# A graph layer over 50,000 nodes: when the first node tiles are loaded, where their first results wait, and the order of work at the handover from edges to nodes

## The chip, the cores and the metric

The kernel runs on one core of a Trainium2 chip. The metric is the device time of one execution in microseconds; lower is better. Before the change it was 1519.27 us, the median of three runs (1517.34 to 1519.79).

## The reference

`x` is 50000 x 512 in fp32; `src` and `dst` are 12,500 edges, sorted by `dst`; `w` is 512 x 1024.

```python
h = maximum(layernorm(x), 0)
summed = segment_sum(h[src], dst)                  # one row for each node
mean = summed / maximum(in_degree, 1)
out = x + relu(concat([h, mean], -1) @ w.T)
```

## The kernel before, in words

Work is in tiles of 128 rows. There are two stages.

**Edge stage**, 98 tiles of 128 edges, loop body six tiles. For tile k, GpSimd gathers `x[src]` into one of six slots of `xe`; VectorE takes the statistics; ScalarE writes the normalised rows `he` (three slots, line 653); TensorE turns them (line 1210); VectorE sums runs of equal `dst` by a scan into `agg` (line 1005). ScalarE rounds `agg` to the high part `op_hi` (line 667), VectorE takes the rest `op_lo` (line 1017), and TensorE multiplies both by the second half of the weights: twelve matmuls of 512 columns into `ps_a` (lines 1174 to 1177, called product k below). ScalarE divides by the degree into `a_out` (three slots, line 680) and SyncE stores it to the scratch tensor `edge_rows` (line 337). TensorE may start product k only when line 680 has read product k-2, and line 680 may write a slot of `a_out` only when the store of three tiles earlier has landed.

**Node stage**, 391 tiles in groups of three, loop body six groups. SyncE loads a group twice: as rows into `xn`, which lies over the list of targets `d_all` (line 323, called row load), and transposed into `x_turned` (line 331, turned load), 768 KB each. TensorE spreads the means over partitions (line 1195, at the head of each group, needs the statistics of line 867), VectorE subtracts them into `ps_c` (line 923), ScalarE takes the high part `h_hi` (line 630) and VectorE the rest `h_lo` (line 934), and TensorE makes the node products, twelve matmuls each, into three buffers `ps_y` in turn. VectorE then adds the edge part (line 1114): it multiplies the gathered row of `edge_rows` (GpSimd, line 540, six slots of `xe` again) by a scale, adds `ps_y`, and writes a slot of `a_out`. ScalarE applies the ReLU (line 720), GpSimd adds `x` (line 551), and SyncE stores the group.

Each engine runs its own list in the written order. For the first node tiles, the waits that matter are these. Node product k+3 waits for the edge part of tile k, since it reuses its buffer. The edge part of tile 0 waits for its gathered row, and the gathers of nodes wait until every tile of `edge_rows` is stored. The edge part of tile k+3 waits for the addition of tile k. In the last twelve or so edge tiles the loops already carry the statistics, the centring and the first high and low parts of node group 0, at places given by the number of tiles left. The row loads of groups 0 to 4 are issued right behind the stores of edge tiles 84 to 88, the turned loads of groups 0 to 2 behind those of tiles 84 to 86 (lines 344 to 351).

Of the kernel before, what the change touches and what calls it, by code (L numbers as in the profile page):

```python
# [16 lines left out]
def build(nc, x, xt, src, dst, wt, out):  # L17
# [37 lines left out]
    with ctx:  # L55
# [68 lines left out]
        y = a_out  # L124

# [91 lines left out]
        n_product = sem("n_product")  # L217
        n_y = sem("n_y")
# [3 lines left out]
        CHAIN = 6  # L222

# [63 lines left out]
        def _(sp):  # L287
# [46 lines left out]
            def store_edges(it, k):  # L334

                sp.wait_ge(e_out, it * EB + k + 1)
                sp.dma_start(a_tiles[:, bass.ds(it * EB + k, 1), :],
                             a_out[:, k % 3:k % 3 + 1, :]).then_inc(e_stored[k % 3], 16)
                if k == 1 and (not isinstance(it, int) or (it + 2) * EB < TE):

                    if not is_first(it):
                        sp.wait_ge(targets_loaded, it * 16)
                    load_targets(it + 2, 1, targets_loaded)
                if isinstance(it, int) and EAHEAD <= it * EB + k < EAHEAD + XR - 1:

                    load_group(0, it * EB + k - EAHEAD)
                    if it * EB + k - EAHEAD < 3:
                        load_turned(0, it * EB + k - EAHEAD)


            EAHEAD = (TE - 2 * EB - 2) // EB * EB
            loop(sp, TE, EB, store_edges, 2 * EB + 2)
# [31 lines left out]
        def _(pool):  # L384
# [171 lines left out]
            for k in range(3):  # L556
                gather_waits(0, k)
                gather_nodes(0, k)

            def node_step(it, k):  # L560
                if k % U == 0:
                    copy_slots(it, k + U)
                gather_waits(it, k + 3)
                if not (is_first(it) and k == 0):
                    add_x(it, k - 1)
                gather_nodes(it, k + 3)
# [6 lines left out]
        def _(act):  # L573
# [117 lines left out]
            def edge_step(it, k):  # L691
                e_norm(it, k + 3)
                if not (is_first(it) and k == 0):
                    e_scale(it, k - 1)
                e_high(it, k + 2)
                if k % 2 == 1:
                    e_sqrt(it, (k + 5) // 2)
                if is_first(it) and 1 <= k <= FC:
                    w_high(FC + k - 1)
                left = e_left(it, k)  # L700
                if left == 7:
                    n_moments(0, 0)
                elif left == 5:
                    n_sqrt(0, 0)
                elif left == 4:
                    n_moments(0, 1)
                elif left == 3:
                    n_high(0, 0)
                elif left == 2:
                    n_sqrt(0, 1)  # L710
# [11 lines left out]

            def node_step(it, k):

                if not (is_first(it) and k == 0):
                    n_relu_step(it, k - 1)
                if k % U == 0:
                    n_moments(it, k // U + 2)
                    n_high(it, k // U + 1)
                if k % U == U - 1:  # L730
                    n_sqrt(it, k // U + 2)

# [5 lines left out]
        def _(dve):  # L738
# [361 lines left out]
            def n_edge_part(it, k):  # L1100
# [5 lines left out]
                dve.wait_ge(n_product, it * NB + k + 1)  # L1106
# [5 lines left out]
                else:  # L1112
# [3 lines left out]
                                               in1=ps_y[k % 3][0:rows, :], op0=ALU.mult, op1=ALU.add).then_inc(n_y, 1)  # L1116
# [3 lines left out]
            def node_step(it, k):  # L1120
# [6 lines left out]
                if not (is_first(it) and k == 0):  # L1127
                    n_edge_part(it, k - 1)
# [9 lines left out]
                if k % U == 1:  # L1138
                    n_low(it, k // U + 1)
                if k % U == U - 1:  # L1140
# [8 lines left out]
        def _(pe):  # L1149
# [88 lines left out]
            def node_step(it, k):  # L1238
# [8 lines left out]
                if not (is_first(it) and k < 3):  # L1247
# [29 lines left out]
```

## Time and profile before

| | before |
|---|---|
| median of three runs | 1519.27 us |
| profiled execution, its own time | 1521.4 us |
| its span, first to last instruction | 1519.5 us |
| TensorE busy | 1469.5 us (97%) |
| VectorE busy | 1340.9 us (88%) |
| ScalarE busy | 909.1 us (60%) |
| GpSimd busy | 1163.1 us (77%) |
| mean granted TensorE clock | 0.997 |
| moved by the transfer engines, slices of the node stage | 271 to 293 GB/s, but for the first and the last |
| a gather of the edge stage, example | issued at 303.04, its tile's statistics at 310.71 |

The durations come from one profiled execution. TensorE's busy time is modelled at the ends of its matmuls. The edge stage fills the first 356 us of the span, the node stage the rest.

### The profile page before, as it was taken

The numbers are of one execution on the slowest core, as the hardware profiler recorded it, in microseconds if no ns is written. First come the engines' busy times: TensorE is split into PE (matmuls) and PEld (weight loads), VectorE is DVE, ScalarE is ACT, GpSimd is POOL, SyncE is SP. The second block draws the span as 40 slices with busy tenths as digits, with TensorE's granted clock in tenths as the row PEclk, the third lists the DMA queues.
The fourth block names the chain that finished last, engine by engine and source line by source line (L and its number), as shares of the span: only waits on it lengthen the run. The fifth ranks groups of instructions, "written<-read, shape, count | busy, mean of one in ns | idle before, by whom it ended". The sixth has DMA issues, their size and how long they took to land.

```text
span 1519.5 us, 29442 instructions
## 1 busy us (share of the span) xinstructions
PE 1469.5 (97%) x6660; PEld 1171.8 (77%) x6660; DVE 1340.9 (88%) x3199; ACT 909.1 (60%) x1786; POOL 1163.1 (77%) x1220
## 2 busy tenths in 40 slices
PE   4999999988999999999999999999999999999997
PEld 3788888867888787777777777777777877777775
DVE  6999999977888888888888888888888888888885
ACT  3666666655655665665666566556656656656663
POOL 5677777744887888888888887888888788788886
PEclk9999999999999999999999999999999999999999
DMA  5676767784888787878878887877887788788773
GB/s 164 177 187 186 184 183 183 183 277 143 280 293 289 283 286 290 289 281 283 290 283 290 287 289 284 286 282 285 291 289 287 286 288 291 271 293 292 284 272 128
DMA packets 116510, 390.95 MB, mean 257 GB/s; under 512 B 34848, under 2 KB 35268, under 8 KB 116232
## 3 DMA queue, kind: packets, MB, share of 16 engines
q1 hardware_dynamic: 74056, 341.59, 62.7%
q0 software_dynamic: 42432, 49.12, 13.4%
q8 instruction: 8, 0.13, 0.0%
q14 instruction: 14, 0.11, 0.0%
HBM read 341.71 MB, written 128.39 MB: 309 GB/s over the span
## 4 chain that ended last, share of the span: by engine, by line
issue 28%; PE 27%; ACT 21%; DVE 19%; DVEq 3%; DMA 2%; ACTq 0%; POOL 0%; POOLq 0%; SPq 0%
ACT h_hi L630 11%; PE ps_a L1174 6%; PE ps_a L1175 6%; PE ps_a L1177 6%; DVE a_out L1114 6%; ACT n_turn L595 5%; PE ps_h L1210 2%; PE ps_h L1174 2%; PE ps_h L1175 2%; PE ps_h L1177 2%; ACT n_turn L599 2%; ACT n_sum L597 2%; DVE n_small L896 1%; DVE ps_a L900 1%; DMA edge_rows<-a_out 1%
## 5 line engine op out<-in xcount | busy, mean ns | idle before, releaser
L551 POOL TENSOR_TENSOR d_all<-d_all,a_out 128x512 f32<-128x512 f32 x391 | 505.2, 1292 | 157.1 <-ACT a_out L720 139.7
L720 ACT ACTIVATE a_out<-a_out,n_small 128x512 f32<-128x512 f32 x391 | 281.4, 720 | 441.6 <-DVE a_out L1114 441.6
L540 POOL DMA_INDIRECT xe<-edge_rows,node_idx x391 | 398.2, 1018 | 67.5 <-issue 32.7
L1174 PE MATMUL ps_h<-w_hi,h_hi 128*128 128x512 f32 x1044 | 424.1, 406 | 0.0
L1175 PE MATMUL ps_h<-w_lo,h_hi 128*128 128x512 f32 x1044 | 412.7, 395 | 0.0
L934 DVE SCALAR_TENSOR_TENSOR h_lo<-ps_c,h_hi 128x1536 fp32r<-128x1536 f32 x131 | 228.9, 1748 | 68.8 <-ACT h_hi L630 68.8
L1177 PE MATMUL ps_h<-w_hi,h_lo 128*128 128x512 f32 x1044 | 285.8, 395 | 0.0
L1177 PEld LDWEIGHTS ps_h<-w_hi,h_lo 128*128 128x128 f32 x1044 | 195.8, 188 | 48.4
L923 DVE TENSOR_TENSOR ps_c<-x_turned,ps_m 128x1536 f32<-128x1536 f32 x131 | 228.5, 1745 | 2.0 <-issue 2.0
L1175 PEld LDWEIGHTS ps_h<-w_lo,h_hi 128*128 128x128 f32 x1044 | 196.8, 189 | 42.2
L1174 PEld LDWEIGHTS ps_h<-w_hi,h_hi 128*128 128x128 f32 x1044 | 196.7, 188 | 41.1
L1174 PE MATMUL ps_a<-w_hi,h_hi 128*128 128x512 f32 x520 | 205.7, 396 | 0.0
L1175 PE MATMUL ps_a<-w_lo,h_hi 128*128 128x512 f32 x520 | 205.1, 394 | 0.0
L1114 DVE SCALAR_TENSOR_TENSOR a_out<-xe,n_small,ps_h 128x512 f32<-128x512 f32 (+1 forms) x261 | 188.7, 723 | 10.2 <-PE ps_h L1177 5.3
L630 ACT ACTIVATE h_hi<-ps_c 128x1536 fp32r<-128x1536 f32 x131 | 187.4, 1430 | 0.9 <-DVE ps_c L923 0.9
L858 DVE BATCH_NORM_STATS2 n_bn<-d_all 128x6 f32<-128x512 f32 (+1 forms) x261 | 179.0, 686 | 0.0
L1174 PE MATMUL ps_a<-w_hi,op_hi 128*128 128x512 f32 x392 | 163.8, 418 | 10.0 <-ACT a_out L680 6.5
L1005 DVE TENSOR_TENSOR_SCAN agg<-goes_on,agg,ps_h 128x128 f32<-128x128 f32 x388 | 163.9, 462 | 1.3
L1175 PE MATMUL ps_a<-w_lo,op_hi 128*128 128x512 f32 x392 | 155.8, 397 | 0.0
L1177 PE MATMUL ps_a<-w_hi,h_lo 128*128 128x512 f32 x520 | 142.6, 395 | 0.0
L667 ACT ACTIVATE op_hi<-agg 128x512 fp32r<-128x512 f32 x98 | 61.9, 632 | 118.9 <-DVE agg L1005 118.9
L455 POOL DMA_INDIRECT xe<-x,edge_idx x92 | 97.5, 1059 | 40.3 <-issue 38.7
(103 smaller groups left out, 1984.5 us busy)
## 6 DMA issues: line engine op xcount, KB each, us to landing
d_all<-x SPq DMA_DIRECT2D x130, 768.0 KB, 4.5
x_turned<-xt SPq DMA_DIRECT2D x130, 768.0 KB
out<-d_all SPq DMA_DIRECT2D x130, 768.0 KB, 3.7
edge_rows<-a_out SPq DMA_DIRECT2D x98, 256.0 KB, 3.8
xe<-edge_rows,node_idx POOLq DMA_INDIRECT x391, 2.8
d_all<-sorted_dst SPq DMA_DIRECT2D x16, 384.0 KB, 4.7
w_rows<-wt SPq DMA_DIRECT2D x2, 1024.0 KB, 7.4
xe<-x,edge_idx POOLq DMA_INDIRECT x92, 5.1
```

What stands on the lines that cost most here:

```text
L540: pool.indirect_dma_start(gathered[0:rows, r, :], None, a_dram, bass.IndirectOffsetOnAxis(node_idx[0:rows, (k // U) % 3, k % U:k % U + 1], 0),
L551: nc.gpsimd.tensor_tensor(place, place, y[0:rows, n_place(k), :], ALU.add).then_inc(n_added, 1)
L630: nc.scalar.activation(h_hi[:, g % 2, :, 0:u * rows], ps_c[:, :, 0:u * rows], ACT.Relu).then_inc(n_hi, 1)
L720: nc.scalar.activation(y[0:rows, n_place(k), :], y[0:rows, n_place(k), :], ACT.Relu, scale=n_small[0:rows, (k // U) % 3, 4, k % U:k % U + ...
L858: nc.vector.bn_stats(n_bn[0:rows, g % 3, u, :], xn[0:rows, g, u, :]).then_inc(n_stats, 1)
L923: nc.vector.tensor_tensor(ps_c[:, :, 0:u * rows], x_turned[:, g % 3, :, 0:u * rows], means, ALU.subtract).then_inc(n_centered, 1)
L934: nc.vector.scalar_tensor_tensor(out=h_lo[:, g % 2, :, 0:u * rows], in0=ps_c[:, :, 0:u * rows], scalar=0.0, in1=h_hi[:, g % 2, :, 0:u * ro ...
L1005: scanned = nc.vector.tensor_tensor_scan(agg[:, k % 3, c, :], goes_on[:, k % 2, :], ps_h[k % 2][:, c * P:(c + 1) * P], 0.0 if first else a ...
L1114: nc.vector.scalar_tensor_tensor(out=y[0:rows, n_place(k), :], in0=gathered[0:rows, k % 6, :], scalar=n_small[0:rows, (k // U) % 3, 5, k % ...
L1174: nc.tensor.matmul(ps[0:rows, :], hi[:, c, 0:rows], w_hi[:, w0 + c, :], start=(c == 0), stop=False)
L1175: nc.tensor.matmul(ps[0:rows, :], hi[:, c, 0:rows], w_lo[:, w0 + c, :], start=False, stop=False)
L1177: last = nc.tensor.matmul(ps[0:rows, :], lo[:, c, 0:rows], w_hi[:, w0 + c, :], start=False, stop=(c == FC - 1))
```

## The change

There are four edits. (1) SyncE issues the row loads of groups 0 to 4 behind the stores of edge tiles 60, 66, 72, 78 and 84, one in each loop body, and the turned loads of groups 0 to 2 behind those of tiles 63, 69 and 75. (2) ScalarE copies the first three node products from PSUM into `stash`, which is the memory of `he`; the products 3 to 5 wait for these copies and no longer for the edge parts 0 to 2, and these edge parts read the stash. (3) On VectorE the edge parts 0 to 4 stand later, by the table `LATE_PARTS`; ScalarE's ReLUs follow it, and ScalarE's line 680 for edge tile 95 stands before the high part of tile 97 instead of behind the high part of node group 0. (4) GpSimd copies the indices of three groups and issues six gathers before its first addition, and three more between the first three.

```diff
+        stash = he
+        LATE_PARTS = {U: (0,), U + 1: (1, 2), U + 2: (3, 4)}
@@ SyncE, store_edges
-                if isinstance(it, int) and EAHEAD <= it * EB + k < EAHEAD + XR - 1:
-                    load_group(0, it * EB + k - EAHEAD)
-                    if it * EB + k - EAHEAD < 3:
-                        load_turned(0, it * EB + k - EAHEAD)
-            EAHEAD = (TE - 2 * EB - 2) // EB * EB
-            loop(sp, TE, EB, store_edges, 2 * EB + 2)
+                if isinstance(it, int) and it >= EAHEAD:
+                    s = it - EAHEAD
+                    if k == 0 and s < XR - 1:
+                        load_group(0, s)
+                    elif k == EB // 2 and s < 3:
+                        load_turned(0, s)
+            EAHEAD = (TE - 6 * EB - 2) // EB
+            loop(sp, TE, EB, store_edges, 6 * EB + 2)
@@ GpSimd
             copy_slots(0, 0)
-            for k in range(3):
+            copy_slots(0, U)
+            copy_slots(0, 2 * U)
+            for k in range(2 * U):
                 gather_waits(0, k)
                 gather_nodes(0, k)
+            for k in range(U):
+                gather_waits(0, k + 2 * U)
+                gather_nodes(0, k + 2 * U)
+                add_x(0, k)
             def node_step(it, k):
+                if is_first(it) and k < 2 * U:
+                    if k > U:
+                        add_x(it, k - 1)
+                    return
@@ ScalarE, edge_step
+                left = e_left(it, k)
                 e_norm(it, k + 3)
-                if not (is_first(it) and k == 0):
+                if not (is_first(it) and k == 0) and left != 2:
                     e_scale(it, k - 1)
+                if left == 3:
+                    e_scale(it, k)
@@ ScalarE, node stage
+            def n_stash(k):
+                act.wait_ge(n_product, k + 1)
+                nc.scalar.activation(stash[:, k, :], ps_y[k][:, :], ACT.Copy).then_inc(n_stashed, 1)
             def node_step(it, k):
-                if not (is_first(it) and k == 0):
+                lead = is_first(it) and k < 2 * U
+                if not lead:
                     n_relu_step(it, k - 1)
...
+                if lead and k < U:
+                    n_stash(k)
+                elif lead:
+                    for done in LATE_PARTS[k]:
+                        n_relu_step(0, done)
@@ VectorE, n_edge_part and node_step
+                if early:
+                    dve.wait_ge(n_stashed, k + 1)
+                else:
+                    dve.wait_ge(n_product, it * NB + k + 1)
...
+                                               in1=stash[:, k, :] if early else ps_y[k % 3][0:rows, :],
...
+                lead = is_first(it) and k < 2 * U
+                if not lead:
                     n_edge_part(it, k - 1)
...
+                if lead and k >= U:
+                    for done in LATE_PARTS[k]:
+                        n_edge_part(0, done)
@@ TensorE, node_step
+                if is_first(it) and 3 <= k < 6:
+                    pe.wait_ge(n_stashed, k - 3 + 1)
+                elif not (is_first(it) and k < 3):
                     pe.wait_ge(n_y, it * NB + (k - 3 + 1))
```

Line numbers of the changed kernel are shifted: its line 694 is 680 of before, 681 is 667, 644 is 630, 629 is 615, 742 is the new copy, 1144 is 1114, 961 is 934, 950 is 923, 885 is 858.

ScalarE, at the end of the edge stage, from the moments of node group 1 to the last two edge tiles. Before:

```order
110 L602 ACTIVATE n_mv<-n_sum 128x1
111 L680 ACTIVATE a_out<-ps_a,rdeg_col 128x512
112 L667 ACTIVATE op_hi<-agg 128x512
113 L630 ACTIVATE h_hi<-ps_c 128x1536
114 L680 ACTIVATE a_out<-ps_a,rdeg_col 128x512
115 L615 ACTIVATE n_small<-n_mv,eps 128x3
116 L680 ACTIVATE a_out<-ps_a,rdeg_col 128x512 x2
```

The same place in the changed kernel:

```order
110 L616 ACTIVATE n_mv<-n_sum 128x1
111 L694 ACTIVATE a_out<-ps_a,rdeg_col 128x512 x2
112 L681 ACTIVATE op_hi<-agg 128x512
113 L644 ACTIVATE h_hi<-ps_c 128x1536
114 L629 ACTIVATE n_small<-n_mv,eps 128x3
115 L694 ACTIVATE a_out<-ps_a,rdeg_col 128x512 x2
```

The `a_out` of edge tile 95 (row 114 above) now stands in row 111, ahead of `op_hi` and `h_hi`.

VectorE, at the start of the node stage, from the statistics of tile 6 (`n_bn`) to the second centring (`ps_c`) behind it. Before (the rows with `n_small` and `ps_a` are a group's scale):

```order
351 L858 BN_STATS n_bn<-d_all 128x6
352 L1114 SCALAR_TENSOR_TENSOR a_out<-xe,n_small,ps_h 128x512
353 L858 BN_STATS n_bn<-d_all 128x6
354 L934 SCALAR_TENSOR_TENSOR h_lo<-ps_c,h_hi 128x1536
355 L878 RECIPROCAL ps_a<-n_small 128x3
356 L867 BN_AGGR n_mv<-n_bn 128x2 x2
357 L1114 SCALAR_TENSOR_TENSOR a_out<-xe,n_small,ps_h 128x512
```

The changed kernel from the same statistics, and then from the second centring on:

```order
351 L885 BN_STATS n_bn<-d_all 128x6 x2
352 L961 SCALAR_TENSOR_TENSOR h_lo<-ps_c,h_hi 128x1536
353 L905 RECIPROCAL ps_a<-n_small 128x3
354 L894 BN_AGGR n_mv<-n_bn 128x2 x2
```

```order
361 L950 TENSOR_TENSOR ps_c<-x_turned,ps_m 128x1536
362 L885 BN_STATS n_bn<-d_all 128x6
363 L1144 SCALAR_TENSOR_TENSOR a_out<-xe,n_small,he 128x512
364 L885 BN_STATS n_bn<-d_all 128x6
365 L961 SCALAR_TENSOR_TENSOR h_lo<-ps_c,h_hi 128x1536
366 L1144 SCALAR_TENSOR_TENSOR a_out<-xe,n_small,he 128x512 x2
367 L905 RECIPROCAL ps_a<-n_small 128x3
368 L894 BN_AGGR n_mv<-n_bn 128x2 x2
369 L1144 SCALAR_TENSOR_TENSOR a_out<-xe,n_small,ps_h 128x512 x2
```

The first edge part (`a_out<-xe,...`), which stood ahead of the low part of group 1 and the statistics of group 2, now stands behind the centring of group 2; the parts 1 and 2 stand behind the low part of group 2, and 3 and 4 ahead of the scale of group 2.

## Rows read from the trace of the kernel before

**Rows 1.** Page, part 1: busy us (share of the span) and instructions by engine.

```profile
PE 1469.5 (97%) x6660; PEld 1171.8 (77%) x6660; DVE 1340.9 (88%) x3199; ACT 909.1 (60%) x1786; POOL 1163.1 (77%) x1220
```

**Rows 2.** Windows: us, PE, PEld, DVE, ACT, POOL busy (x); PEclk; DMA share; GB/s.

```profile
240.00:280.00 40.00, 40.00 (x201) 32.72 (x200) 39.63 (x136) 25.27 (x44) 29.39 (x38) 1.00 0.74 181
...
360.00:380.00 20.00, 17.10 (x71) 13.53 (x70) 14.89 (x31) 8.40 (x18) 16.08 (x17) 0.91 0.52 186
```

**Rows 3.** Timeline, TensorE, 305 to 390: start, us, instruction [idle before it <-releaser].

```profile
308.38 0.48 PE L1174 MATMUL ps_a<-w_hi,op_hi 128*128 128x512 f32 x1
...
311.61 0.48 PE L1174 MATMUL ps_a<-w_hi,op_hi 128*128 128x512 f32 x1
...
328.12 0.47 PE L1174 MATMUL ps_a<-w_hi,op_hi 128*128 128x512 f32 x1 [3.33 <-ACT a_out L680]
...
334.72 0.47 PE L1174 MATMUL ps_a<-w_hi,op_hi 128*128 128x512 f32 x1 [3.13 <-ACT a_out L680]
...
352.69 0.47 PE L1174 MATMUL ps_a<-w_hi,op_hi 128*128 128x512 f32 x1 [1.40 <-issue]
...
355.56 0.49 PE L1195 MATMUL ps_m<-ident,n_mv 128*128 128x128 f32 x3
...
367.34 0.90 PE L1195 MATMUL ps_m<-ident,n_mv 128*128 128x128 f32 x3 [2.90 <-DVE n_mv L867]
...
368.47 0.63 PE L1175 MATMUL ps_h<-w_lo,h_hi 128*128 128x512 f32 x1
...
377.63 0.49 PE L1195 MATMUL ps_m<-ident,n_mv 128*128 128x128 f32 x3
...
386.36 0.49 PE L1195 MATMUL ps_m<-ident,n_mv 128*128 128x128 f32 x3
```

**Rows 4.** Timeline, ScalarE, 330 to 375.

```profile
333.89 0.69 ACT L680 ACTIVATE a_out<-ps_a,rdeg_col 128x512 f32<-128x512 f32 x1 [4.69 <-DMA edge_rows<-a_out]
...
350.04 0.63 ACT L667 ACTIVATE op_hi<-agg 128x512 fp32r<-128x512 f32 x1 [2.01 <-DVE agg L1005]
...
351.91 0.68 ACT L680 ACTIVATE a_out<-ps_a,rdeg_col 128x512 f32<-128x512 f32 x1
...
370.43 0.61 ACT L595 ACTIVATE n_turn<-d_all 128x512 f32<-128x512 f32 x1
...
372.36 1.44 ACT L630 ACTIVATE h_hi<-ps_c 128x1536 fp32r<-128x1536 f32 x1
```

**Rows 5.** Timeline, VectorE, 315 to 372.

```profile
316.00 0.69 DVE L945 BATCH_NORM_STATS2 e_bn<-xe 128x6 f32<-128x512 f32 x1 [2.19 <-DMA xe<-x,edge_idx]
...
335.13 0.69 DVE L1017 TENSOR_TENSOR op_lo<-agg,op_hi 128x512 fp32r<-128x512 f32 x1 [3.50 <-ACT op_hi L667]
...
350.70 0.69 DVE L1017 TENSOR_TENSOR op_lo<-agg,op_hi 128x512 fp32r<-128x512 f32 x1 [0.70 <-ACT op_hi L667]
...
364.06 0.75 DVE L1114 SCALAR_TENSOR_TENSOR a_out<-xe,n_small,ps_h 128x512 f32<-128x512 f32 x1 [4.28 <-DMA xe<-edge_rows,node_idx]
...
365.33 1.74 DVE L934 SCALAR_TENSOR_TENSOR h_lo<-ps_c,h_hi 128x1536 fp32r<-128x1536 f32 x1
...
369.68 1.75 DVE L923 TENSOR_TENSOR ps_c<-x_turned,ps_m 128x1536 f32<-128x1536 f32 x1
```

**Rows 6.** Transfers: issues, KB, median us to landing, 60 to 300, then 304 to 335; line 337's landing.

```profile
d_all<-sorted_dst SPq DMA_DIRECT2D x13, 384.0 KB, 4.5
xe<-x,edge_idx POOLq DMA_INDIRECT x76, 5.1
...
d_all<-x SPq DMA_DIRECT2D x5, 768.0 KB, 16.0
...
DMA to landing us min/median/max: 2.0/3.8/18.2
```

**Rows 7.** Timeline, GpSimd, 358 to 370.

```profile
359.86 1.09 POOL L540 DMA_INDIRECT xe<-edge_rows,node_idx  x1 [0.83 <-POOL node_idx L520]
...
365.72 1.27 POOL L551 TENSOR_TENSOR d_all<-d_all,a_out 128x512 f32<-128x512 f32 x1
```

More of the change, by code:

```diff
@@ L217, in build @@
         n_product = sem("n_product")
+        n_stashed = sem("n_stashed")
         n_y = sem("n_y")
@@ L563, in node_step @@
                 gather_waits(it, k + 3)
-                if not (is_first(it) and k == 0):
-                    add_x(it, k - 1)
+                add_x(it, k - 1)
                 gather_nodes(it, k + 3)
@@ L699, in edge_step @@
                     w_high(FC + k - 1)
-                left = e_left(it, k)
                 if left == 7:
@@ L721, in n_relu_step @@
                                      scale=n_small[0:rows, (k // U) % 3, 4, k % U:k % U + 1]).then_inc(n_relu, 1)
+            def n_stash(k):
+                act.wait_ge(n_product, k + 1)
+                nc.scalar.activation(stash[:, k, :], ps_y[k][:, :], ACT.Copy).then_inc(n_stashed, 1)
             def node_step(it, k):
-                if not (is_first(it) and k == 0):
+                lead = is_first(it) and k < 2 * U
+                if not lead:
                     n_relu_step(it, k - 1)
@@ L1104, in n_edge_part @@
                 rows = n_rows(it, k)
-                dve.wait_ge(n_product, it * NB + k + 1)
+                if early:
+                    dve.wait_ge(n_stashed, k + 1)
+                else:
+                    dve.wait_ge(n_product, it * NB + k + 1)
                 dve.wait_ge(n_scale, it * XR + k // U + 1)
@@ L1115, in n_edge_part @@
                                                scalar=n_small[0:rows, (k // U) % 3, 5, k % U:k % U + 1],
-                                               in1=ps_y[k % 3][0:rows, :], op0=ALU.mult, op1=ALU.add).then_inc(n_y, 1)
+                                               in1=stash[:, k, :] if early else ps_y[k % 3][0:rows, :],
+                                               op0=ALU.mult, op1=ALU.add).then_inc(n_y, 1)
             dve.wait_ge(mask_set, 2)
@@ L1126, in node_step @@
                     n_aggr_step(it, k // U + 2)
-                if not (is_first(it) and k == 0):
+                lead = is_first(it) and k < 2 * U
+                if not lead:
                     n_edge_part(it, k - 1)
@@ L1246, in node_step @@
                     pe.wait_ge(e_out, TE - 1)
-                if not (is_first(it) and k < 3):
+                if is_first(it) and 3 <= k < 6:
+                    pe.wait_ge(n_stashed, k - 3 + 1)
+                elif not (is_first(it) and k < 3):
                     pe.wait_ge(n_y, it * NB + (k - 3 + 1))
```

## The prediction, made before the changed kernel was run

> **What bounds the kernel now.** I read the page's busy shares first: TensorE is busy 1469.5 of 1519.5 us, 97% [rows 1]. So a gain can come only from places where TensorE stands idle or at the lower clock, and everything behind such a place moves up by what is saved there. The table by windows then says where these are not: in mid edge stage TensorE is busy all 40 of 40 us, with the transfer engines at 0.74 of their time [rows 2]. In the node stage the means of successive groups start 8.73 us apart (377.63 and 386.36) [rows 3], which is three products and the three small matmuls with nothing between. The timeline of TensorE between these two steady stretches has all the loss that this change can reach, in three places.
>
> Place A, the burst of loads. The eight loads of 768 KB are issued behind edge tiles 84 to 88. Row loads then take 16.0 us to land against 4.5 us for a 384 KB load in quiet, and the slowest store takes 18.2 us against a median of 3.8 [rows 6]. ScalarE, which needs a stored slot of `a_out`, stands 4.69 us before 333.89 [rows 4], and TensorE, which needs ScalarE, starts product 91 at 328.12 after 3.33 us idle and product 92 at 334.72 after 3.13 us [rows 3]. VectorE waits once for a gather, 2.19 us [rows 5].
>
> Place B, product 97, the last of the edges. It starts at 352.69 with 1.40 us idle [rows 3]. Its `op_lo` was ready at 350.70 + 0.69 = 351.4 [rows 5]; the buffer was read only by ScalarE's line 680 at 351.91 to 352.59, which stood behind `op_hi` (350.04) and a 1.4 us `h_hi` [rows 4].
>
> Place C, the handover. The first edge part waits 4.28 us for its gathered row, until 364.06. Behind it in VectorE's list stand `h_lo` of group 1 (365.33) and the statistics of group 2 [rows 5]. TensorE idles 2.90 us before 367.34 and then runs matmuls of 0.63 us at a clock that is 0.91 in the mean of that window, so part of it is at the lower of the two levels, 1.2 instead of 2.4 GHz [rows 2, 3].
>
> **The change part by part.** I keep the clock of the old trace.
>
> Loads and edge order (edits 1 and the tile-95 part of 3). Products start 3.234 us apart before the burst: product 86 at 308.38, product 87 at 311.61 [rows 3]. Undisturbed, product 92 would start at 311.61 + 5 x 3.234 = 327.8 instead of 334.72: 6.9 us. On to product 97: four more intervals with turns (3.23 each, one with the 0.25 us of means) and, for the last two, which have no turn, 2.8 each, give 327.8 + 3 x 3.23 + 0.25 + 2 x 2.8 = 343.3. Is VectorE ready then? From `op_lo` 93 at 335.13 to `op_lo` 97 at 350.70 it took 15.57 us [rows 5]; the burst delayed the start, not this stretch. TensorE turns tile 93 in front of product 91 (324.1 to 324.5 undisturbed); scan 1.5, `op_hi` 0.6, and waits between bring `op_lo` 93 to 327.0; plus 15.57 plus 0.69 is 343.3 again. So both limits give 343.3, and A and B together save 352.69 - 343.3 = 9.4 us. Of this about 1.2 (352.6 - 351.4) is the moved line 680: if it stayed, it would be late next. Moving it costs ScalarE nothing: `op_hi` 97 stands idle 2.01 us for the scan anyway [rows 4], and the 0.68 us fits in, since product 95 ends 1.8 us before that scan does.
>
> What the spread loads cost. Eight transfers of 0.79 MB in 24 tiles (78 us) add 81 GB/s to 181 [rows 2], 262 in all. In the node stage the same engines move 271 to 293 by the page's slices. The loop already carries one load of 384 KB in each body without a wait of VectorE. A gather lands 5.1 us after issue [rows 6] and is used some 7.5 us after it (issued at 303.04, statistics at 310.71 in the timelines of GpSimd and VectorE). In the burst, where 1.5 MB was issued just behind a gather and more followed, VectorE waited 2.19 us [rows 5], and TensorE did not feel it: product 90 started on time. One load of half that size should overrun the gather's spare time by 1 us at most, and TensorE's lead over VectorE covers that. Bounds: 0, and 8 x 0.4 = 3.2 us if a third or so of the overrun adds up. I take 0.5, near the row that shows a wait hidden. A store behind one load loses about 2 us of the 5 it has to spare.
>
> Handover (edits 2, 3, 4). From the means of group 1 (355.56) to those of group 3 (377.63) it takes 22.07 us for two groups that need 2 x 8.73 = 17.46 [rows 3]. So at most 4.6 us can go. In the new order VectorE does `h_lo` 1 without waiting for the gather: statistics of tiles 6 and 7 to 360.3, `h_lo` 1 to 362.1, statistics of group 2 at 362.4, and TensorE wants the means at 355.56 + 8.73 = 364.3. That stall goes, and with it the lower clock. The copies into the stash (about 0.65 us, like line 680) fall in ScalarE's idle time: 359.7, 361.5, and 364.4 when product 2 ends; product 3 wants the first at 364.6, product 5 the third at 370.2. Nothing of the copies is on the path.
>
> What is late next. VectorE centres group 2 when TensorE has spread the means (364.9 to 366.6), statistics, edge part 0 to 367.9, statistics, `h_lo` 2 to 370.2, parts 1 and 2 to 371.5, statistics of group 3 to 371.7 (TensorE wants them at 373.0), part 3 to 372.4. Part 4 needs addition 1. GpSimd: gather 0 at 359.86 as before [rows 7] (the two extra index copies of 0.2 us run in the 0.83 us wait), the sixth gather ends by 367.4; addition 0 from 369.1 (ReLU 0 comes behind the moments, 1.9 us, and `h_hi` 2, 1.44 us [rows 4]) to 370.4, gather 7 waits for part 1 (370.9), so addition 1 ends at 373.3. Part 4 is held for 1.0 us, to 374.1; scale of group 2, part 5 behind addition 2 (375.7) to 376.5, centring 3 to 378.1, moments and `h_hi` 3 on ScalarE to 380.5, `h_lo` 3 to 382.3, statistics of group 4 at 382.6. TensorE wants them at 373.0 + 8.73 = 381.75. I count 0.9 us here (bounds 0 and 2.5, as each term of this chain is good to half a microsecond). From then on VectorE gains: it is busy 88% of the time [rows 1], so about 0.9 us each group.
>
> The three edge parts that read the stash now have two operands in SBUF, where the third operand was in PSUM. The nearest row, `op_lo`, has two such operands and takes 0.69 us [rows 5], but GpSimd runs no addition in the edge stage. An addition takes 1.27 us [rows 7], so three parts could lose 0 to 3.8 us; by my times only part 1 meets the end of addition 0. I take 0.3. The Trainium skill, "SBUF — State Buffer", in its list of rules on the shared port pair, states that a VectorE instruction with two SBUF inputs contends with a GpSimd instruction that reads SBUF, the second to issue waiting for the first; by that rule part 1, due at 370.2, would wait for the addition's end at 370.4, and the sum would move by 0.2 us against no contention at all; no row of this trace shows such a pair.
>
> The sum: 9.4 - 0.5 + 4.6 - 0.9 - 0.3 = 12.3 us. The profiled execution took 1521.4 us (span 1519.5); it would take 1509.1. It lies 2.1 above the median of the three runs, so from that median, 1519.27, the forecast is 1507.0 us.
>
> **The rivals.** (1) The spread loads still stall the edges. For it: the slack of a gather is small, and a load of 384 KB comes one tile behind each row load. Against it: product 90 on time in the burst. With 3 to 5 us lost in all, the time is 1510.5 to 1512. (2) The handover gives little: the late edge parts leave VectorE and GpSimd 4 to 5 us behind, and TensorE loses this over the next groups instead of once. For it: part 4 and part 5 both wait for additions. Against it: GpSimd needs 2.5 us a tile against 2.9, and has no gathers in front of additions 3 to 5. With 1 us saved instead of 3.4 the time is 1509.5; with nothing, 1510.5. (3) The second to issue of VectorE and GpSimd waits each time, also for GpSimd's index and gather work: 2 us more, 1509. (4) Slower: each of the eight loads, in tiles 60 to 85, holds the gather behind it so that VectorE waits the 2.19 us of [rows 5], and in a stage where both engines run at the same rate this is not won back. 8 x 2.19 = 17.5 us lost against 9.4 + 3.4 = 12.8 gained: 1524. It decides from 12.8 / 8 = 1.6 us a load. Against it: that wait was behind two loads at once, and cost TensorE nothing. (5) That the change does not do what it says, for example that the burst's wait came from something other than the loads: the landing time of 18.2 us speaks against that.
>
> **How the numbers follow.** Forecast as worked out, 1505 to 1509: 0.60. Rival 1: 0.15. Rival 2: 0.13. Rival 3: 0.05. Rival 4, in full or in half: 0.04. Rival 5 and no change: 0.03. A measurement of this kernel tells 0.2%, 3 us, from no change. Rivals 1 to 3 all remain faster by more than that: faster 0.93, same 0.03, slower 0.04. The three runs of before spread over 2.5 us, so the range goes from 1504.0 (all of 14 us and a low median) to 1511.5.
>
> **What would show it.** TensorE has no idle time over 0.5 us between edge tiles 84 and 97, and line 680 never waits for a store: place A right. Product 97 starts right after its `op_lo`, near 343 plus what the loads cost: place B. Means of groups 1, 2 and 3 come 8.73 us apart and the clock stays full: place C; those of group 4 come up to 1 us late: the debt. A wait of VectorE for gathers in tiles 60 to 86 gives the cost of the loads. The prediction is wrong if such waits reach TensorE at each load, or if the gaps between the means of groups 4 to 10 add up to over 2.5 us.

## The result, and the profile after

The changed kernel takes 1515.98 us, the median of 22 runs (1514.76 to 1518.03). The kernel before takes 1519.23 us, also the median of 22 runs (1517.34 to 1521.79). The ratio is 0.9977, with a 95% interval of 0.9971 to 0.9984. The forecast was 1507.0 us with a range of 1504.0 to 1511.5. The time fell, as forecast, but of the 12.3 us expected only 3.3 came.

The profiled execution took 1516.99 us, at a mean granted clock of 0.998, against 1521.4 us before; that is 4.4 us less. Part 1 of the page answers to [rows 1]:

```profile
span 1515.2 us, 29351 instructions
PE 1471.0 (97%) x6660; PEld 1170.8 (77%) x6660; DVE 1346.0 (89%) x3199; ACT 911.4 (60%) x1789; POOL 1165.6 (77%) x1220
```

VectorE (DVE) has the same 3199 instructions as before, and yet is busy 5.1 us longer (1346.0 against 1340.9). The edits move VectorE's instructions and give three of them another source, but add none, so this is the first sign of where to look.

Next comes TensorE's timeline from the last edge product on. It answers to [rows 3]; the columns are start, duration, instruction, and in brackets the idle time before it and what ended it.

```profile
345.05 0.50 PE L1209 MATMUL ps_a<-w_hi,op_hi 128*128 128x512 f32 x1 [0.18 <-DVE op_lo L1044]
...
347.95 0.49 PE L1230 MATMUL ps_m<-ident,n_mv 128*128 128x128 f32 x3
...
356.68 0.49 PE L1230 MATMUL ps_m<-ident,n_mv 128*128 128x128 f32 x3
...
365.40 0.49 PE L1230 MATMUL ps_m<-ident,n_mv 128*128 128x128 f32 x3
...
373.67 0.47 PE L1209 MATMUL ps_a<-w_hi,h_hi 128*128 128x512 f32 x1 [2.17 <-DVE a_out L1144]
...
379.61 0.54 PE L1230 MATMUL ps_m<-ident,n_mv 128*128 128x128 f32 x3 [1.38 <-DVE n_mv L894]
...
388.40 0.49 PE L1230 MATMUL ps_m<-ident,n_mv 128*128 128x128 f32 x3
...
458.26 0.51 PE L1230 MATMUL ps_m<-ident,n_mv 128*128 128x128 f32 x3
...
467.98 0.51 PE L1230 MATMUL ps_m<-ident,n_mv 128*128 128x128 f32 x3 [0.81 <-DVE n_mv L894]
```

The x3 rows are the means of groups 1, 2, 3, 4, 5, 13 and 14. Held against the starts before, they show at which group the gain comes and goes:

| means of group | before | after | gain so far |
|---|---|---|---|
| 1 | 355.56 | 347.95 | 7.6 |
| 2 | 367.34 | 356.68 | 10.7 |
| 3 | 377.63 | 365.40 | 12.2 |
| 4 | 386.36 | 379.61 | 6.8 |
| 5 | 395.09 | 388.40 | 6.7 |
| 13 | 464.90 | 458.26 | 6.6 |
| 14 | 473.63 | 467.98 | 5.7 |
| 130, the last | 1499.39 | 1495.05 | 4.3 |

At group 3 the whole expected gain is there, and 5.5 us of it are gone one group later. Another 1.0 us goes at group 14 and 1.3 us over the 116 groups behind it. The table by windows shows group 4 as idle time together with a lower clock (columns as in [rows 2]):

```profile
370.00:375.00 5.00, 2.83 (x12) 2.01 (x11) 4.88 (x6) 1.41 (x4) 2.79 (x4) 0.95 0.96 323
375.00:380.00 5.00, 3.62 (x12) 2.50 (x12) 4.45 (x9) 3.10 (x6) 3.28 (x4) 0.71 0.96 344
```

From group 3 to group 4 it takes 14.21 us in place of 8.73. Of the 5.48 extra, 2.17 + 1.38 = 3.55 us is idle, and the remaining 1.9 is matmuls at a granted clock of 0.71 in the mean of the second window, so in part at the lower of its two levels of 1.2 and 2.4 GHz. Before, the clock was lower at the handover, one group earlier [rows 2, 3]. What has to be explained is who was late. VectorE is busy 4.88 of 5 us in the first window, but with only 6 instructions. Its timeline there:

```profile
367.29 0.75 DVE L1144 SCALAR_TENSOR_TENSOR a_out<-xe,n_small,ps_h 128x512 f32<-128x512 f32 x1 [1.81 <-POOL d_all L556]
...
368.33 3.82 DVE L923 TENSOR_SCALAR n_small<-n_small 128x3 f32<-128x3 f32 x1
372.19 0.16 DVE L925 TENSOR_TENSOR n_small<-n_small,ps_a 128x3 f32<-128x3 f32 x1
...
372.77 0.75 DVE L1144 SCALAR_TENSOR_TENSOR a_out<-xe,n_small,ps_a 128x512 f32<-128x512 f32 x1
```

An instruction on three columns takes 3.82 us, where the edge part on 512 columns ahead of it takes 0.75. It is line 923, `c = 1.5 - 0.5 q`, in the chain that turns a group's variance into its scale. It is not recorded as a wait, so no view of waits names it; the edge part of tile 5 behind it (372.77) is what product 8 waits for. Over the whole program the line shows how unusual that is. The columns are the count, then min/median/max in ns, first the kernel after:

```profile
L923 DVE TENSOR_SCALAR n_small<-n_small x131: 149/186/3820, 350.8 to 1502.0; 128x3 f32<-128x3 f32 x130, 80x1 f32<-80x1 f32 x1
```

and the same line of the kernel before:

```profile
L896 DVE TENSOR_SCALAR n_small<-n_small x131: 150/178/322, 358.4 to 1506.3; 128x3 f32<-128x3 f32 x130, 80x1 f32<-80x1 f32 x1
```

GpSimd's timeline over the same time:

```profile
362.08 1.32 POOL L556 TENSOR_TENSOR d_all<-d_all,a_out 128x512 f32<-128x512 f32 x1
...
367.31 1.01 POOL L545 DMA_INDIRECT xe<-edge_rows,node_idx  x1 [0.16 <-issue]
368.34 3.78 POOL L556 TENSOR_TENSOR d_all<-d_all,a_out 128x512 f32<-128x512 f32 x3
```

Three additions in a row run from 368.34 to 372.12, and line 923 lies over them from 368.33 to 372.15. They stand back to back because the gathers are now issued 6 to 8 tiles ahead, so the steps in which additions 2 to 4 run hold no gather.

### The profile page after: what moved, and what is told of

It is laid out like the page before. It is cut to its first block, busy times and chain, and to the rows that moved or that the text cites. A ratio compares the mean times of both kernels' runs of the same rounds, so it can differ in the third digit from the quotient of the medians.

```text
span 1515.2 us, 29351 instructions
## 1 busy us (share of the span) xinstructions
PE 1471.0 (97%) x6660; PEld 1170.8 (77%) x6660; DVE 1346.0 (89%) x3199; ACT 911.4 (60%) x1789; POOL 1165.6 (77%) x1220
## 4 chain that ended last, share of the span: by engine, by line
issue 29%; PE 23%; ACT 22%; DVE 21%; DVEq 3%; DMA 1%; ACTq 0%; POOL 0%; POOLq 0%; SPq 0%
ACT h_hi L644 11%; DVE a_out L1144 6%; PE ps_a L1209 6%; PE ps_a L1210 6%; ACT n_turn L609 6%; PE ps_a L1212 6%; PE ps_h L1245 2%; ACT n_turn L613 2%; DVE n_small L923 2%; ACT n_sum L611 2%; DVE ps_a L927 2%; DVE ps_a L905 1%; DVE n_small L921 1%; DVE n_small L925 1%; DVE n_small L937 1%
## 5 line engine op out<-in xcount | busy, mean ns | idle before, releaser
L1144 DVE SCALAR_TENSOR_TENSOR a_out<-xe,n_small,ps_h 128x512 f32<-128x512 f32 x259 | 187.6, 724 | 7.1 <-PE ps_h L1212 5.1
```

The source lines that it names most:

```text
L1144: nc.vector.scalar_tensor_tensor(out=y[0:rows, n_place(k), :], in0=gathered[0:rows, k % 6, :], scalar=n_small[0:rows, (k // U) % 3, 5, k % ...
```

## The experiments

Each kernel was timed beside the kernel before on the same chip; a ratio below 1 is faster than before, and the brackets behind a ratio are its 95% interval. The kernel before took 1518.7 to 1520.9 us on the chips used, so kernels are compared by their ratios. Positions in a timeline come from one profiled execution of each kernel. Such a position has a scatter: group 1 starts at 355.56 in the kernel before and at 354.70 with `q` in PSUM, an edit whose first use stands behind that place. Theory A says that line 923, with source and destination both in SBUF, is held for as long as GpSimd is at its additions. Its rivals: the work is merely in a bad order, or GpSimd's debt alone makes group 4 late (rival 2 of the prediction).

### The suspected instruction reads PSUM instead

```diff
-        n_root, n_std = ps_a[1][:, 0:U], ps_a[1][:, U:2 * U]
+        n_root, n_std, n_half = ps_a[1][:, 0:U], ps_a[1][:, U:2 * U], ps_a[1][:, 2 * U:3 * U]
...
+                q = n_half[0:rows, 0:u]
```

`q`, written by line 921 and read by line 923, moves into PSUM; nothing else is changed. Made once in the kernel after:

> The changed kernel with one edit: the product q of each node group's scale is written to PSUM, so that the tensor_scalar behind it reads PSUM and no longer both reads and writes SBUF. Theory (VectorE's tensor_scalar was locked out by GpSimd's three additions in a row, 3.82 us instead of 0.15 to 0.19): the op is back at under 0.3 us in group 2, the means of group 4 start 9 to 10.5 us behind those of group 3 instead of 14.2, and the time falls by 4 to 5 us, to about 1511.5. Rival (the debt: the late edge parts wait for additions, and the long duration is only how that wait shows): the gap stays near 14 us and the time at 1516.

and once in the kernel before:

> The kernel before with the same edit (q in PSUM). Theory of the lock: no addition there runs back to back with another, the tensor_scalar took 0.32 us at most, and TensorE sets the pace, so no change: 1519.2, within 1 us. Rival (the PSUM operand helps or harms by itself in every group): 130 groups times a tenth of a microsecond would show as several us.

In the kernel after this gives 1511.14 us, ratio 0.9944 [0.9931, 0.9957], so one operand brings 5 us. Line by line, VectorE, the whole program and the place itself:

```profile
L924 DVE TENSOR_SCALAR n_small<-ps_a x131: 153/161/164, 350.2 to 1496.2; 128x3 f32<-128x3 f32 x130, 80x1 f32<-80x1 f32 x1
367.72 0.16 DVE L924 TENSOR_SCALAR n_small<-ps_a 128x3 f32<-128x3 f32 x1
```

GpSimd and TensorE of the same kernel:

```profile
367.71 3.81 POOL L556 TENSOR_TENSOR d_all<-d_all,a_out 128x512 f32<-128x512 f32 x3
...
364.78 0.49 PE L1231 MATMUL ps_m<-ident,n_mv 128*128 128x128 f32 x3
...
376.01 0.54 PE L1231 MATMUL ps_m<-ident,n_mv 128*128 128x128 f32 x3 [2.33 <-DVE n_mv L894]
```

The three additions still take 3.81 us at the same place, and the instruction now passes beside them in 0.16 us. So its length was contention with GpSimd and not its own work. The group takes 11.23 us in place of 14.21 (9 to 10.5 had been expected): 3.0 back, and 2.5 still lost. (Of these 3.0 us, 0.7 go again before group 13.) In the kernel before, where no additions stood in a row, the same edit gives 1518.16 us, 0.9987 [0.9978, 0.9996]. No change was expected there; it is 2 us faster. So the contest costs something in each group, in the kernel before too. With `q` in PSUM on both sides the change is worth 1518.16 - 1511.14 = 7.0 us, where it is worth 3.3 without. Of the 9 us that were missing, line 923 therefore accounts for about 3.7: 3.0 - 0.7 at and behind group 4, and the rest in the steady stage. The stretch from the means of group 20 to those of group 130 measures it apart from the handover, in all kernels run:

| kernel | us from group 20 to 130 |
|---|---|
| before | 972.74 |
| before, loads spread | 972.60 |
| after | 973.99 |
| after, a second time | 973.66 |
| after, loads in their old place | 973.58 |
| after, scale ahead of the late parts | 973.37 |
| before, `q` in PSUM | 971.12 |
| after, `q` in PSUM | 971.18 |
| the other five with `q` in PSUM | 970.71 to 971.09 |

The seven kernels with `q` in PSUM agree within 0.5 us, whatever their order. Without it the old order loses 1.6 us, and the new order 2.3 to 2.9.

The trace also shows where in a group the contest is. Of the 131 instances in the kernel before, 125 begin while GpSimd issues a gather, and 123 of these end 0.03 us before the issue does, whether they take 0.17 us or 0.32. One of the longer ones, beside its gather:

```profile
703.43 1.01 POOL L540 DMA_INDIRECT xe<-edge_rows,node_idx  x1 [0.16 <-issue]
704.09 0.32 DVE L896 TENSOR_SCALAR n_small<-n_small 128x3 f32<-128x3 f32 x1
```

The instance of the same group with `q` in PSUM, in the kernel before:

```profile
702.36 1.01 POOL L540 DMA_INDIRECT xe<-edge_rows,node_idx  x1 [0.16 <-issue]
702.94 0.16 DVE L897 TENSOR_SCALAR n_small<-ps_a 128x3 f32<-128x3 f32 x1
```

It begins 0.58 us into the issue and is over 0.27 us before its end. With `q` in SBUF, the other two of the 125 begin in the first 0.31 us of an issue and take 0.17 us. So in the steady stage it is the later part of a gather's issue that holds the instruction, by 0.15 us at most.

### The two halves of the change, each alone

Edit 1 alone (spread loads, in the kernel before), and everything but edit 1 (in the kernel after, its loads put back to where they were):

```diff
-                if isinstance(it, int) and EAHEAD <= it * EB + k < EAHEAD + XR - 1:
+                if isinstance(it, int) and it >= EAHEAD:
...
-            EAHEAD = (TE - 2 * EB - 2) // EB * EB
+            EAHEAD = (TE - 6 * EB - 2) // EB
```

> The kernel before with the spread loads alone. Theory that place A was worth what the changed kernel's edges show: the means of group 1 start near 349 us instead of 355.56, the handover is as before (22 us for two groups), and the time is about 1513, below the changed kernel. Rival (the gain at the edges is given back in the handover by another way, as the gathers of the first nodes were late anyway): 1516 to 1518.

> The changed kernel with the loads in their old place, so the stash, the later edge parts, the gathers and the moved line 680 alone. Theory: place B gives 1.2 us, the handover gives 4.6 and gives 5.5 back one group later: 1518.5 to 1519.5. Rival (the 5.5 us came with the new position of the loads): 1513.5 to 1514.

Loads alone: 1514.01 us, 0.9960 [0.9947, 0.9973]; the interval touches that of the whole change (0.9971 to 0.9984) only at its edge. The rest alone: 1521.56 us, 1.0013 [1.0004, 1.0021], so slightly slower than before, and 2 us above what was expected. Its profiled execution, at 1520.51 us, doesn't show where these 2 us are. The means of groups 1 and 3 of the first, and of 3 and 4 of the second:

```profile
348.88 0.49 PE L1197 MATMUL ps_m<-ident,n_mv 128*128 128x128 f32 x3
...
370.51 0.49 PE L1197 MATMUL ps_m<-ident,n_mv 128*128 128x128 f32 x3
```

```profile
369.38 0.49 PE L1228 MATMUL ps_m<-ident,n_mv 128*128 128x128 f32 x3
...
383.59 0.54 PE L1228 MATMUL ps_m<-ident,n_mv 128*128 128x128 f32 x3 [1.41 <-DVE n_mv L892]
```

The loads alone bring 355.56 - 348.88 = 6.7 us at group 1, and the time keeps nearly all of it. The handover edits bring 377.63 - 369.38 = 8.3 us at group 3 and lose 5.5 at once, with the same 14.21 us as in the whole change. The step that takes the gain away belongs to the handover edits and doesn't need the loads.

### The order of the scale and the late parts

In the kernel after, `n_chain_step` and `n_scale_step` of group 2 stand ahead of edge parts 3 and 4:

```diff
+                if k % U == U - 1:
+                    n_chain_step(it, k // U + 1)
+                    n_scale_step(it, k // U + 1)
                 if lead and k >= U:
                     for done in LATE_PARTS[k]:
                         n_edge_part(0, done)
-                if k % U == U - 1:
-                    n_chain_step(it, k // U + 1)
-                    n_scale_step(it, k // U + 1)
```

> The changed kernel with VectorE's order alone altered: in the lead the scale of a group stands before the late edge parts 3 and 4, so that its tensor_scalar runs about 365.3, before the three additions in a row of GpSimd (368.3 to 372.1). Theory of the lock: the tensor_scalar meets one addition at most (under 1.5 us), the means of group 4 start 10 to 12 us behind those of group 3 instead of 14.2, and the time falls by 2.5 to 4 us, to about 1512.5. Rival (what the other experiment removed was a property of the SBUF operand itself, not of the meeting with the additions): the duration of the op stays near 3.8 us and the time at 1516.

1513.39 us, 0.9960 [0.9943, 0.9976]. The means of group 4 start 13.3 us behind those of group 3, where 10 to 12 had been expected, and nothing is lost at group 14. The line ahead of the late parts, on VectorE:

```profile
364.70 2.02 DVE L923 TENSOR_SCALAR n_small<-n_small 128x3 f32<-128x3 f32 x1
```

and GpSimd of the same kernel:

```profile
364.37 1.01 POOL L545 DMA_INDIRECT xe<-edge_rows,node_idx  x1 [1.41 <-DVE a_out L1144]
365.40 1.28 POOL L556 TENSOR_TENSOR d_all<-d_all,a_out 128x512 f32<-128x512 f32 x1
366.84 1.01 POOL L545 DMA_INDIRECT xe<-edge_rows,node_idx  x1 [0.16 <-issue]
```

The long duration follows GpSimd's work and not the place in VectorE's list. The instruction is held from within the issue of a gather, through the addition behind it, and let go at 366.72, in the 0.16 us that GpSimd stands idle. Back-to-back work on GpSimd thus counts as one stretch: 2.02 us here, 3.82 us over three additions in the kernel after. From group 3 to group 20 the move saves 2.1 us against the kernel after (153.55 against 155.66); the two ratios, 0.9960 and 0.9977, have intervals that overlap. The order matters too, but less than the operand.

### What is left at group 4

Edge part 1 reads its product from the stash in SBUF and has its gathered row there too. In the kernel after its two operands met addition 0 (362.08, 1.32 us). The three parts that read the stash, of the kernel after:

```profile
L1144 DVE SCALAR_TENSOR_TENSOR a_out<-xe,n_small,he x3: 735/739/1502, 359.5 to 363.9; 128x512 f32<-128x512 f32 x3
```

Part 1 took 1.50 us and the other two 0.74. On top of PSUM for `q`, it was moved one step earlier, to clear the addition:

```diff
-        LATE_PARTS = {U: (0,), U + 1: (1, 2), U + 2: (3, 4)}
+        LATE_PARTS = {U: (0, 1), U + 1: (2,), U + 2: (3, 4)}
```

> The kernel with q in PSUM, and the edge part 1 moved ahead of the low part of group 2, so that it runs before GpSimd's addition 0 begins. Theory (part 1, with two SBUF operands, met addition 0 and took 1.50 instead of 0.74 us, and that wait reached TensorE by way of gather 7 and addition 1, for which part 4 waited 1.81 us): both parts take 0.74 us, part 4 waits under 0.6 us, the gap to the means of group 4 falls from 11.2 to 9 to 10 us, and the time from 1511.1 to about 1509.8. Rival (TensorE gets no gain that VectorE's cycle of 8.6 us a group does not follow): the gap falls, but the loop boundary takes it back and the time stays at 1511.

1508.81 us, 0.9932 [0.9916, 0.9948]. The parts and the means of group 4:

```profile
L1145 DVE SCALAR_TENSOR_TENSOR a_out<-xe,n_small,he x3: 735/746/891, 359.6 to 363.2; 128x512 f32<-128x512 f32 x3
375.76 0.54 PE L1231 MATMUL ps_m<-ident,n_mv 128*128 128x128 f32 x3 [1.33 <-DVE n_mv L894]
```

The longest part goes from 1.50 to 0.89 us, and TensorE's idle time before group 4 from 2.33 to 1.33. Part 4 still waits 1.49 us for addition 1, where under 0.6 had been expected, but counted from the means of group 3 it starts 1.0 us earlier than with `q` in PSUM alone. From group 3 to group 13 it takes 89.59 us against 90.60, so 1.0 us is saved over these groups. The ratios, 0.9932 and 0.9944, are too near one another to show this.

### The last 1.3 us of the edges

Group 1 came at 347.95, and 355.56 - 8.9 = 346.7 had been expected. Two things could be seen ahead of it on VectorE and ScalarE: one gather waited for, and the moments of group 0 that stand in ScalarE's list ahead of a normalisation. TensorE is idle for 0.66 us behind that normalisation, before the turn at 331.56; the prediction wanted nothing over 0.5 there. VectorE, then ScalarE, of the kernel after:

```profile
315.01 0.69 DVE L972 BATCH_NORM_STATS2 e_bn<-xe 128x6 f32<-128x512 f32 x1 [1.13 <-DMA xe<-x,edge_idx]
328.71 0.69 DVE L1044 TENSOR_TENSOR op_lo<-agg,op_hi 128x512 fp32r<-128x512 f32 x1 [0.38 <-ACT op_hi L681]
...
344.30 0.69 DVE L1044 TENSOR_TENSOR op_lo<-agg,op_hi 128x512 fp32r<-128x512 f32 x1 [0.70 <-ACT op_hi L681]
```

```profile
328.77 0.62 ACT L609 ACTIVATE n_turn<-d_all 128x512 f32<-128x512 f32 x1
...
330.71 0.80 ACT L667 ACTIVATE he<-xe,e_small 128x512 f32<-128x512 f32 x1
```

Each was removed, on top of PSUM for `q`: the loads one loop body (six tiles) earlier, and the moments of group 0 split over two tiles.

```diff
-            EAHEAD = (TE - 6 * EB - 2) // EB
-            loop(sp, TE, EB, store_edges, 6 * EB + 2)
+            EAHEAD = (TE - 7 * EB - 2) // EB
+            loop(sp, TE, EB, store_edges, 7 * EB + 2)
```

> The kernel with q in PSUM, and all the spread loads six edge tiles earlier (54 to 78). Theory (the last row load, behind edge tile 84, delayed the one gather for which VectorE waited 1.13 us, and TensorE's lead did not cover it): no wait for a gather at the end of the edges, the means of group 1 start near 346.3 instead of 347.3, and the time is about 1510.1. Rival (the gathers of that place are late by GpSimd's own issue): the wait stays and the time at 1511.

```diff
-                if left == 7:
-                    n_moments(0, 0)
+                if left == 8:
+                    n_moments(0, 0, (0,))
+                elif left == 7:
+                    n_moments(0, 0, (1,))
```

> The kernel with q in PSUM, and ScalarE's four moment operations of node group 0 split over edge tiles 90 and 91, two and two. Theory (the 1.9 us of moments stood in one piece before the normalisation of tile 94 or 95 and cost TensorE 0.3 to 0.8 us, which the burst had hidden before): the interval between the two turns falls from 3.7 or 4.1 to 3.3 us and the time by 0.5 us. Rival (op_lo of tile 97 on VectorE sets product 97 in any case): the turn moves, product 97 does not, and the time stays at 1511.1.

1510.24 us, 0.9940 [0.9925, 0.9956], and 1510.25 us, 0.9940 [0.9924, 0.9956]: neither can be told from the kernel with `q` in PSUM alone (0.9944). Both did in the trace what was wanted at that place. In the one the gather's wait at the end of the edges is gone, though four others of 0.3 to 1.0 us stand at earlier tiles. In the other the longest interval between two normalisations falls from 5.74 to 3.95 us, and TensorE's idle time there is gone. Still the means of group 1 start at 347.22 and 347.25, against 347.33, so neither wait had set the start of group 1.

### All four together, and the spread loads with PSUM only

All four edits (`q` in PSUM, part 1 earlier, loads earlier, moments split):

> The kernel with q in PSUM, part 1 earlier, the loads one body earlier and the moments of group 0 in two halves. Theory A (the gains add where TensorE waits: 2.3 from part 1, 0.9 from the loads, 0.9 from the moments, each against 1511.1): 1507. Theory B (VectorE's cycle holds TensorE in the handover and at the loop boundary, so what arrives earlier there waits there): 1508 to 1509, no better than part 1 alone (1508.8) by more than 1 us.

1510.10 us, 0.9925 [0.9911, 0.9939]: not better than the first two of them (0.9932) by more than the interval. At group 5 VectorE waits for the gathered row of an edge part:

```profile
381.23 0.75 DVE L1150 SCALAR_TENSOR_TENSOR a_out<-xe,n_small,ps_h 128x512 f32<-128x512 f32 x1 [1.72 <-DMA xe<-edge_rows,node_idx]
```

The kernel with only the moments split has the same wait, 1.72 us at 382.32, and with its loads unmoved. So it doesn't come from the earlier loads; what makes this gather late was not tested.

The kernel before with edit 1 and `q` in PSUM, but none of the handover edits:

> The kernel before with the spread loads and with q in PSUM, without the stash, the later edge parts, the earlier gathers and the moved line 680. Theory (the handover edits gain 5.8 us until group 3 and give nearly all of it back by group 14): 1512, within 1 us of the same kernel with all the handover edits (1511.1). Rival (the handover edits are worth their 5.8 us once the lock is gone): 1516 to 1517.

1511.61 us, 0.9935 [0.9921, 0.9948], against 0.9944 [0.9931, 0.9957] with the handover edits. These can't be told apart: once line 923 is out of the contest, stash, written-out order and early gathers together are worth nothing that can be measured, and moving part 1 a step earlier (0.9932) doesn't change that.

The changed kernel once more, to see whether 3.82 us was an accident of one execution:

> The changed kernel once more, for its spread and a second profile. If the lock is an effect of the order and not of chance, the tensor_scalar of group 2 takes 3.8 us again, the means of group 4 start 14.2 us behind those of group 3, and the time is 1516 within 1 us.

1516.55 us, 0.9968 [0.9956, 0.9980]. Line 923 over the whole program:

```profile
L923 DVE TENSOR_SCALAR n_small<-n_small x131: 150/186/3824, 350.5 to 1501.5; 128x3 f32<-128x3 f32 x130, 80x1 f32<-80x1 f32 x1
```

The longest instance is again 3.82 us, and group 4 again takes 14.21 us, so both profiled executions of this kernel show it. This time group 5 takes 1.4 us more than 8.73 and group 14 nothing.

## Why the prediction was wrong, step by step

**Loads and edge order: the mechanism was right, 1.3 us too much.** No wait for a store is left on line 694 (680 before), as against 4.69 us in [rows 4]. Product 97 waits for `op_lo` alone, with 0.18 us idle: place B is gone. From `op_lo` 93 to `op_lo` 97 it took 344.30 - 328.71 = 15.59 us; 15.57 was expected. The miss is in the start of this stretch. "Scan 1.5, `op_hi` 0.6, and waits between bring `op_lo` 93 to 327.0" was put together from durations, and no row had it; it came at 328.71, and at 328.08 with `q` in PSUM, whether the gather's wait was there or not (327.99). (The prediction also writes "four more intervals with turns" where its sum has three; three is what the trace shows.) A and B with the loads gave 7.6 us in place of 8.9. What makes up the rest isn't settled: the two candidates that the trace offered were both removed to no effect, and 0.9 us of such a difference can be the scatter of single executions.

**The spread loads: right in kind.** VectorE waited once for 1.13 us and TensorE didn't feel it. 0.5 us was taken; removing the wait moved group 1 by 0.1.

**The handover: right to 0.1 us, and then paid back.** Groups 1, 2 and 3 are 8.73 and 8.72 us apart, and the gain rises by 12.23 - 7.61 = 4.6 us, as worked out. The clock did stay up there.

**"What is late next": the step that failed.** 0.9 us was counted for the debt and 0.3 us for the port; group 4 cost 5.5 us, twice the 2.5 us that the prediction itself named as the sign of being wrong. The edits to `q` and part 1 divide it. 3.0 us is line 923 beside three additions, a mechanism the sum didn't have at all. It had "scale of group 2" as an item without a price, since five instructions of under 0.2 us each seemed to be nothing. 1.0 us more goes with part 1: it was to meet only the end of addition 0, priced at 0.3 us, and was lengthened by 0.8; gather 7, addition 1 and part 4 (1.81 us idle at 367.29) stand behind it. The remaining 1.5 us is the debt proper, by this subtraction; 0.9 had been counted.

The prediction did weigh the rule on two SBUF operands, and looked for instructions that the change altered. The costly one was not altered; only its neighbours on the other engine were. The Trainium skill, "SBUF — State Buffer", section "Who interferes with whom", says that `tensor_scalar` too can take the pair of ports shared with GpSimd, and that the one that issues first keeps it while the other blocks. The Trainium skill, "VectorE: DVE Perf Modes", section "Mode 2×_2P — use both read ports for one tensor", says that this form needs its operand in SBUF. By these two rules line 923 is held by an addition and its twin with `q` in PSUM isn't. The trace agrees: 3.82 us against 0.16. It differs in two points, and the measurement decides. The section has the ports kept for the whole instruction of the other engine, while line 923 stayed held over three of them; and line 923 is recorded as starting 0.01 us ahead of the first addition, yet it is the one that waited.

**"From then on VectorE gains", 0.9 us each group: wrong.** This took a busy share of 88% for spare speed. The statistics' lead over TensorE shows it. In the kernel before, VectorE's aggregate of group 13 starts 1.47 us ahead of TensorE's means, and that of group 14 only 0.54:

```profile
463.43 0.22 DVE L867 BATCH_NORM_AGGREGATE n_mv<-n_bn 128x2 f32<-128x6 f32 x2
...
473.09 0.22 DVE L867 BATCH_NORM_AGGREGATE n_mv<-n_bn 128x2 f32<-128x6 f32 x2
```

(the means are at 464.90 and 473.63). The change of loop body at group 14 costs VectorE 0.9 us, and before it was paid from this lead. After, group 5 has the aggregate at 387.93 and the means at 388.40, a lead of 0.47, and ahead of group 13 it is still 0.47. From one centring to the next VectorE takes

```profile
382.02 1.75 DVE L950 TENSOR_TENSOR ps_c<-x_turned,ps_m 128x1536 f32<-128x1536 f32 x1
...
390.65 1.75 DVE L950 TENSOR_TENSOR ps_c<-x_turned,ps_m 128x1536 f32<-128x1536 f32 x1
```

8.63 us to TensorE's 8.73, since centring, `h_hi` on ScalarE and `h_lo` follow on one another. So TensorE pays 1.0 us at group 14. The other kernels bear this out. With the scale ahead of the late parts the lead at group 13 was 1.55 us, and group 14 lost nothing; with `q` in PSUM and the loads one body earlier it was 1.05, and 0.3 us were lost. The second execution of the changed kernel paid 1.4 us at group 5 instead, had a lead of 1.8 us from it, and lost nothing at group 14. From group 20 on the lead is 0.5 us in every kernel, the one before included, and each change of loop body, every six groups, costs TensorE about 0.6 to 0.7 us. No run changed the lead alone.

**The ends of the sum.** 7.6 + 4.6 - 5.5 - 1.0 - 1.3 = 4.4 us is what the profiled executions show; the medians are 3.3 apart, as the profiled execution of before was 2.2 us above its median and that of after 1.0. The last 1.3 us are the 116 groups behind group 14, and the prediction had no term for them. They are a steady price of line 923. With `q` in PSUM the two orders run equally fast (971.12 and 971.18 us from group 20 to 130), and without it the new one is 1.25 us slower. The recorded durations hold about half of that: 29.0 us in all after against 24.7 before, less the 3.6 added at the one place, is 0.7. Where the rest goes was not looked for.

**The rivals.** Rival 2 ("the handover gives little") described what happened, for the larger part by another cause. Rival 3 had the right resource. It was priced at 2 us, for index and gather work, when one instruction beside three additions cost 3.0 by itself.

The lowest median is that of the changed kernel with `q` in PSUM and part 1 a step earlier: 1508.81 us, 0.9932 [0.9916, 0.9948]. All four edits together (0.9925) and the kernel before with nothing but the spread loads and `q` in PSUM (0.9935) can't be told from it; the last is the smallest change that gets this far.

## What to carry to other kernels

When an edit puts several GpSimd instructions in a row, go through everything that VectorE does beside them and ask which of it has source and destination in SBUF, however small; here an operand in PSUM took it out of the contest. Look also at groups of equal instructions whose max is far above their median, since a held instruction shows as duration and not as idle time. And count an engine's power to catch up from one turn of its dependent chain, not from its busy share.

## What the runs showed of the hardware

- A VectorE instruction on 128x3 elements was held for 3.8 us, 20 times its median of 0.19 us. It stayed held over three GpSimd additions in a row, and in another kernel over a gather's issue and an addition (2.02 us); it got through only where GpSimd had finished.
- The issue of a gather (1.01 us) holds it as well: 123 of the 131 instances of the kernel before end 0.03 us before an issue does. Two that began in the first 0.31 us of an issue passed in 0.17 us, while in another kernel one that began at 0.33 us was held (364.70, issue from 364.37). Where in the issue the hold begins isn't measured beyond that.
- With its source in PSUM the same instruction never took more than 0.164 us in 131 instances.
- An edge part with two SBUF operands took 1.50 us beside an addition, and 0.74 without.
- Even without a pile-up the contest costs something in each group: 1.6 us over 110 groups in the old order, 2.3 to 2.9 in the new one.
